# Quarter products paired anew in the attention stage of a vision block, and the second norm's shift moved to the last stage

**Trace summary.** The page is one execution under the profiler, slowest core; times in us unless marked ns, Lnnn a source line. Parts: engine busy times, 40 slices in busy tenths (PEclk is TensorE's granted clock), DMA queues, the critical chain, the costliest instruction groups (busy, mean ns, idle before and its releaser), DMA issues. The chain is left out here.

```text
span 3144.9 us, 109482 instructions
## 1 busy us (share of the span) xinstructions
PE 2878.9 (92%) x42512; PEld 1855.3 (59%) x42512; DVE 2090.1 (66%) x3747; ACT 1990.6 (63%) x3766; POOL 1836.7 (58%) x2039
## 2 busy tenths in 40 slices
PE   7887999999999999999999999999599999999998
PEld 2332566665656565656565666665377777767775
DVE  1223476777777777777777777776366666666665
ACT  2443477777777777777777778776244444444444
POOL 0222476677777777777777777775355555555553
PEclk9998698999999999999999999998799999999999
DMA  5553111111111111111111111111887786877861
GB/s 132 150 143 93 23 44 39 39 45 40 45 41 45 40 45 41 45 40 45 41 45 40 44 41 44 43 42 33 145 140 128 118 136 115 138 129 121 131 105 32
DMA packets 235601, 231.29 MB, mean 74 GB/s; under 512 B 117808, under 2 KB 230448, under 8 KB 232368
## 3 DMA queue, kind: packets, MB, share of 16 engines
q1 hardware_dynamic: 235440, 229.05, 36.9%
HBM read 151.17 MB, written 77.76 MB: 73 GB/s over the span
## 5 line engine op out<-in xcount | busy, mean ns | idle before, releaser
L637 POOL TENSOR_TENSOR kex<-ks,cw 112x294 f32<-112x294 f32 x1024 | 775.5, 788 | 289.9 <-ACT ks L948 289.9
L736 PE MATMUL ps_t<-cw,s 113*98 113x113 f32 x3072 | 408.0, 270 | 102.5 <-ACT s L964 65.7
L736 PEld LDWEIGHTS ps_t<-cw,s 113*98 113x98 f32 x3072 | 294.2, 130 | 268.1 <-ACT s L964 159.1
L971 ACT ACTIVATE pt<-ps_t 98x588 f32<-98x588 f32 x512 | 334.9, 654 | 123.5 <-PE ps_t L736 120.1
L1103 DVE TENSOR_REDUCE mx<-s 113x12 f32<-113x588 f32 x512 | 392.2, 766 | 17.6
L1096 DVE TENSOR_TENSOR s<-ps_s,bias 113x588 f32<-113x588 f32 x512 | 391.7, 765 | 17.2 <-PE ps_s L724 13.1
L751 PEld LDWEIGHTS ps_o<-vs,pt 98*49 98x49 f32 x12288 | 307.7, 127 | 140.2 <-DVE on L1127 72.8
L724 PE MATMUL ps_s<-kex,q 48*49 48x294 f32 x4096 | 378.0, 431 | 1.4 <-issue 1.1
L1350 POOL TENSOR_TENSOR v<-ya 128x448 f32<-128x448 f32 x112 | 106.1, 947 | 450.3 <-PE ps_b L1396 428.7
L964 ACT ACTIVATE s<-s 113x588 f32<-113x588 f32 x512 | 348.2, 680 | 3.4 <-DVE s L1109 3.3
L631 POOL TENSOR_TENSOR s<-s,mx 113x588 f32<-113x588 f32 x256 | 300.2, 1173 | 68.6 <-DVE mx L1103 68.6
(11 more groups left out here) (149 smaller groups left out, 6087.0 us busy)
## 6 DMA issues: line engine op xcount, KB each, us to landing
ya<-y_chunks SPq DMA_DIRECT2D x64, 532.9 KB, 10.0
y_chunks<-y SPq DMA_DIRECT2D x256, 76.1 KB, 1.8
xin<-x_chunks SPq DMA_DIRECT2D x256, 73.5 KB, 2.6
xres<-x_chunks SPq DMA_DIRECT2D x256, 73.5 KB, 2.0
x_chunks<-xo SPq DMA_DIRECT2D x256, 73.5 KB, 1.8
out<-xr SPq DMA_DIRECT2D x32, 588.0 KB, 6.4
yb<-y_chunks SPq DMA_DIRECT2D x96, 177.6 KB, 6.3
xr<-x_chunks SPq DMA_DIRECT2D x32, 514.5 KB, 8.1
```

Source lines behind the costliest of these rows:

```text
L637: ins = pool.tensor_tensor(kex[a][:, win, :, :], ks[:, win, :].unsqueeze(1).to_broadcast([PP, HEADS, N]), w("head").unsqueeze(2).to_broadc ...
L736: mm = pe.transpose(ps_t[0:2 * N, i, j * 2 * BO:j * 2 * BO + QP], s_sb[d][:, i, part], w("ident"))
L971: act.activation(pt[d][:, :, :, :, :].rearrange("q i j u n -> q i (j u) n"), ps_t[0:2 * N, :, 0:HEADS * BO].rearrange("q i (g n) -> q i g ...
```

**Starting point.**

| | us |
|---|---|
| median of the timed runs | 3240.32 |
| the profiled execution's own time | 3146.7 |
| its span | 3144.9 |
| TensorE busy (PE) | 2878.9 (92%) |
| VectorE busy (DVE) | 2090.1 (66%) |
| ScalarE busy (ACT) | 1990.6 (63%) |
| GpSimd busy (POOL) | 1836.7 (58%) |

**Task.**

```python
shortcut = x
h = _layer_norm(x, ln1_g, ln1_b)
h = jnp.roll(h, (-SHIFT, -SHIFT), axis=(1, 2))
xw = _window_partition(h, WS).reshape(-1, N, C)
qkv = xw @ w_qkv + b_qkv
...
q, k, v = (qkv[0] * SCALE, qkv[1], qkv[2])
attn = jnp.einsum('whnd,whmd->whnm', q, k)
...
attn = jax.nn.softmax(attn.reshape(-1, HEADS, N, N), axis=-1)
o = jnp.einsum('whnm,whmd->whnd', attn, v)
...
o = o @ w_proj + b_proj
...
x = shortcut + o
y = _layer_norm(x, ln2_g, ln2_b)
y = jax.lax.conv_general_dilated(y, w_ffn1, (1, 1), 'SAME', dimension_numbers=dn)
y = y * bn1_scale + bn1_shift
y = jax.nn.gelu(y, approximate=False)
y = jax.lax.conv_general_dilated(y, w_ffn2, (1, 1), 'SAME', dimension_numbers=dn)
y = y * bn2_scale + bn2_shift
return x + y
```

**Patch.** The values are computed channel-major by a straight product, like queries and keys. ScalarE copies them out twice over (`value_channels`), and eight transposes turn them to rows; before, 16 products of 8 windows and two images made the rows directly, from an `h` that GpSimd had doubled. Outputs are turned by four transposes of whole duos of windows instead of 16 products with a selecting matrix. Queries and keys are now crossed products. The four-quarter sets become queries with variance, keys with second variance, values with projection, and the two centers. The first norm of a chunk runs one chunk earlier, its second variance one chunk later. The factor of the second norm goes into ScalarE's copy of the centered values; its shift is no longer added but folded into the bias of the feed-forward GELU, with border pixels filled with the negative shift. The lead-in and lead-out of the loop run through `body` with parts left out.

```diff
-            def twice(n):
-
-                pool.wait_ge(h_done, n + 1)
-                if has(n, -1):
-                    pool.wait_ge(v_mm, n)
-                pool.nop(nofuse=True)
-                pool.tensor_copy(h[:, :, 1, :], h[:, :, 0, :]).then_inc(h_twice, 1)
...
             def outputs(n, a):
 
                 pe.wait_ge(o_set, n * 2 + 2)
+                if has(n, -1):
+                    pe.wait_ge(x2_set, n)
+                pe.nop(nofuse=True)
+                for d in range(DUOS):
+                    mm = pe.transpose(ps_k[0:PP, d * 2 * BO:d * 2 * BO + QP],
+                                      on[a][:, d, :, :].rearrange("q i c -> q (i c)")[:, 0:PP], w("ident"))
+                mm.then_inc(ot_mm, 1)
+
+            def queries_and_variance(n):
+
+                if has(n, 1):
+                    pe.wait_ge(h_done, n + 2)
                 if has(n, 2):
-                    pe.wait_ge(k_set, n + 3)
-                for win in range(NWC):
-                    for img in range(2):
-                        mm = pe.matmul(ps_k[BO * img:BO * img + C, win * N:(win + 1) * N], on[a][:, win, :],
-                                       w("pick")[:, img * N:(img + 1) * N], start=True, stop=True)
-                mm.then_inc(ot_mm, 1)
-
...
+                    pe.wait_ge(squared, n + 3)
+                if has(n, -3):
+                    pe.wait_ge(squared2, n - 2)
                 pe.nop(nofuse=True)
                 for i in range(2):
-                    if first:
-                        mq = straight(ps_m[:, 0, :], wqs, h[:, :, 0, :], i)
-                    if second:
-                        mp = crossed(ps_m[:, 1, :], w("wp"), ot, i)
-                if first:
+                    if has(n, 1):
+                        mq = crossed(ps_m[:, 0, :], wqs, h, i)
+                    if has(n, 2):
+                        mv = straight(ps_m[:, 1, :], w("sum"), sq, i)
+                if has(n, 1):
                     mq.then_inc(q_mm, 1)
-                if second:
-                    mp.then_inc(proj_mm, 1)
-
...
+            def keys_and_variance2(n):
+
+                if has(n, 1) and has(n, -2):
+                    pe.wait_ge(ot_set, n - 1)
+                if has(n, 1):
+                    pe.wait_ge(q_set, n + 2)
                 if has(n, -3):
-                    pe.wait_ge(ot_set, n - 2)
+                    pe.wait_ge(squared2, n - 2)
                 pe.nop(nofuse=True)
                 for i in range(2):
-                    mm = straight(ps_k, wks, h[:, :, 0, :], i)
-                mm.then_inc(k_mm, 1)
+                    if has(n, 1):
+                        mk = crossed(ps_k, wks, h, i)
+                    if has(n, -3):
+                        m2 = straight(ps_m[:, 0, :], w("sum"), sq2, i)
+                if has(n, 1):
+                    mk.then_inc(k_mm, 1)
+                if has(n, -3):
+                    m2.then_inc(var2_mm, 1)
+
+            def values_and_projection(n):
+
+                if has(n, 2):
+                    pe.wait_ge(ln_done, n + 3)
+                if has(n, 1):
+                    pe.wait_ge(k_set, n + 2)
+                if has(n, -2):
+                    pe.wait_ge(ot_set, n - 1)
+                pe.nop(nofuse=True)
+                for i in range(2):
+                    if has(n, 1):
+                        mv = straight(ps_m[:, 1, :], wvs, h, i)
+                    if has(n, -2):
+                        mp = crossed(ps_k, w("wp"), ot, i)
+                if has(n, 1):
+                    mv.then_inc(v_mm, 1)
+                if has(n, -2):
+                    mp.then_inc(proj_mm, 1)
 
             def value_rows(n):
 
 
-                pe.wait_ge(h_twice, n + 1)
-                pe.wait_ge(q_set, n + 1)
-                if has(n, -3):
-                    pe.wait_ge(squared2, n - 2)
-                if has(n, 1):
-                    pe.wait_ge(squared, n + 2)
+                pe.wait_ge(vc_set, n + 1)
+                if has(n, -4):
+                    pe.wait_ge(ln2_done, n - 3)
                 pe.nop(nofuse=True)
                 for win in range(NWC):
-                    for img in range(2):
-                        rows = slice(BO * img, BO * img + C)
-                        mm = pe.matmul(ps_m[0:2 * N, img, win * C:(win + 1) * C],
-                                       h[rows, win, :, :].rearrange("c i k -> c (i k)"),
-                                       wvs[rows, img * C:(img + 1) * C], start=True, stop=True)
-                mm.then_inc(v_mm, 1)
...
+                    mm = pe.transpose(ps_m[0:2 * N, win // 4, win % 4 * 2 * BO:win % 4 * 2 * BO + PP],
+                                      vc[:, win, :, :].rearrange("c s k -> c (s k)"), w("ident")[0:PP, 0:PP])
+                mm.then_inc(vt_mm, 1)
+
+            def centers(n, a):
+
+
+                if has(n, 3):
+                    pe.wait_ge(wrapped, n + 4)
+                if has(n, -2):
                     pe.wait_ge(x2_set, n - 1)
+                if has(n, 1):
+                    pe.wait_ge(v_set, n + 2)
+                if has(n, 2):
+                    pe.wait_ge(ln_done, n + 3)
+                if has(n, -3):
+                    pe.wait_ge(ln2_done, n - 2)
                 pe.nop(nofuse=True)
                 for i in range(2):
-                    if first:
-                        mc = straight(ps_m[:, 0, :], w("center"), xin[a][:, :, SHIFT:XP], i)
-                    if second:
+                    if has(n, 3):
+                        mc = straight(ps_m[:, 0, :], w("center"), xin[1 - a][:, :, SHIFT:XP], i)
+                    if has(n, -2):
                         m2 = crossed(ps_m[:, 1, :], w("center"), xo[a], i)
-                if first:
+                if has(n, 3):
                     mc.then_inc(center_mm, 1)
-                if second:
+                if has(n, -2):
                     m2.then_inc(center2_mm, 1)
 
...
             def body(n, m, a, low):
-                before2, before, after, after2 = has(n, -2), has(n, -1), has(n, 1), has(n, 2)
-                scores(n, 0, a)
+                before, now, after = has(n, -1), has(n, 0), has(n, 1)
+                if now:
+                    scores(n, 0, a)
+                queries_and_variance(n)
                 if before:
                     values(n - 1, 0, 1 - a)
                     transposes(n - 1, 3)
-                queries_and_projection(n, after, before2)
-                scores(n, 1, a)
-                if after:
-                    keys(n + 1)
-                centers(n, after2, before2, a)
+                keys_and_variance2(n)
+                if now:
+                    scores(n, 1, a)
                 if before:
                     values(n - 1, 1, 1 - a)
-                scores(n, 2, a)
-                transposes(n, 0)
+                values_and_projection(n)
+                if now:
+                    scores(n, 2, a)
+                    transposes(n, 0)
                 if after:
                     value_rows(n + 1)
-                scores(n, 3, a)
+                if now:
+                    scores(n, 3, a)
+                    transposes(n, 1)
+                centers(n, a)
                 if before:
                     outputs(n - 1, 1 - a)
-                transposes(n, 1)
-                variances(n, after2, before2)
-                transposes(n, 2)
+                if now:
...
+            def value_channels(n):
+                act.wait_ge(v_mm, n + 1)
+                if has(n, -1):
+                    act.wait_ge(vt_mm, n)
+                act.activation(vc[:, :, :, :], ps_m[0:PP, 1, 0:T2].rearrange("c (w k) -> c w k", w=NWC).unsqueeze(2).to_broadcast(
+                    [PP, NWC, 2, N]), ACT.Copy).then_inc(vc_set, 1)
+
...
-                    act.wait_ge(ymul_done, n)
-                act.activation(xc2[:, :], ps_m[0:PP, 1, 0:T2], ACT.Copy)
+                    act.wait_ge(y_set, n)
+                act.activation(xc2[:, :], ps_m[0:PP, 1, 0:T2], ACT.Identity, scale=w("g2"))
                 if has(n, -1):
                     act.wait_ge(var2_mm, n)
-                act.activation(sq2[BO:PP, :], ps_m[0:C, 1, 0:T2], ACT.Square)
-                act.activation(sq2[0:C, :], ps_m[BO:PP, 1, 0:T2], ACT.Square).then_inc(squared2, 1)
...
-            def y_affine(n, a):
-                act.wait_ge(ymul_done, n + 1)
-                act.activation(y[a][:, :, 1:1 + W], y[a][:, :, 1:1 + W], ACT.Identity, bias=w("be2"),
-                               scale=w("g2")).then_inc(y_set, 1)
-
...
             def body(n, m, a, low):
-                before2, before, after, after2 = has(n, -2), has(n, -1), has(n, 1), has(n, 2)
+                before, now, after = has(n, -1), has(n, 0), has(n, 1)
                 if before:
                     exps(n - 1, 3)
-                if after2:
-                    wrap(n + 2, m + 1, a)
+                if has(n, 3):
+                    wrap(n + 3, m + 1 + a, 1 - a)
+                if after:
```

(214 more changed lines are left out.)

150 lines of the change are left out of this document (61 added, 89 removed).

**After the run.** Change in run time: +19.3%.

The changed kernel takes 3831.36 us (median of ten runs, 3824.11 to 3847.47) beside 3250.14 us of the kernel before (ten runs): the ratio is 1.193, 95% interval 1.188 to 1.199. It is slower by 19%. The profiled execution of the changed kernel spans 3825.8 us, against 3144.9 us before; its executions all had a mean clock of 0.777 to 0.790.

What follows compares the result with a forecast made beforehand. TensorE was taken to bound the attention stage: 2.52 - 1.56 - 0.04 = 0.92 us saved a chunk, 118 us over 128 chunks, some 95 us net after waits, giving 3,145 us, range 3,070 to 3,230.

Steps and rivals of the forecast that it cites:

- TensorE sets the pace: Attention stage, 128 chunks: TensorE busy 281 of a steady 300 us, against 238 on ScalarE, the next engine.
- ScalarE and GpSimd get no more work: Per chunk, ScalarE loses a 0.70 us shift and one square, gains a 0.87 us copy; GpSimd loses the doubling of h.
- The work taken off: TensorE, per chunk: 2.52 us of value and output products go, 1.56 and 0.04 us come; gain 0.92 us.
- Its 12 new transposes: TensorE, per chunk: 8 value and 4 output transposes, about half of the 3.12 us that 24 took, so 1.56 us.
- I give about a fifth of the gain back to waits: Values passing TensorE, ScalarE, TensorE and VectorE within one chunk: new waits 0.2 us a chunk, leaving some 95 us net.
- The way named for the other side: TensorE waits for the values' chain every chunk: 1.3 us instead of 0.2; chance of slower by over 1% 0.11.
- the 3,290 us given for this way: Kernel time if the values' chain cost 1.3 us of new waits a chunk, eating the 0.92 us and costing 50 us more.
- The border rows of the feed-forward stage: Start of the feed-forward stage: it waits for its weights before filling these rows, a few microseconds once.

**Why the prediction was wrong.**

The main cause: in the changed order of work TensorE stands idle for 1.8 us in each attention chunk, ahead of the transposes of the third duo's scores (a duo is two of a chunk's eight windows), and in about half of the chunks for up to 1.7 us more, ahead of the products that center the norms. With these waits its granted clock falls from 2.4 to 1.2 GHz for more than half of the time (mean 0.68 to 0.72 in the chunks, 1.00 in the profile of before). A chunk takes 20.0 us, not 14.29, and the kernel 3831 us instead of the 3,145 us forecast.

How much each part is worth: with useless transposes filling the two waits, and nothing else changed, the clock stayed at 1.00 and the kernel took 3320.5 us. From the first chunk's key copy on ScalarE to the last chunk's, 127 chunks later, a chunk took 14.49 us on average before (its first chunks ran at the lower clock too), 15.86 us with the filled waits and 19.81 us in the changed kernel. So the waits, net of the work removed, cost 1.37 us a chunk or 174 us, and the low clock 3.95 us a chunk or 501 us, of 681 us between the two profiled spans: about three quarters of the loss is the clock. Between the timed medians the loss is 581 us, less than between the profiles, the kernel before having had a lower clock in its timed executions (0.905 to 0.956 in twelve of them) than in the profiled one (0.964).

The steps of the prediction in turn:

- That TensorE sets the pace was right, and is why each wait on it counts in full. That ScalarE and GpSimd get no more work was right too (busy 1950.8 against 1990.6 us, and 1664.2 against 1836.7); it was ScalarE's order, not its load, that TensorE came to wait for.
- The work taken off was right in kind and somewhat small in size. The prediction summed it to 0.92 us a chunk. Its 12 new transposes were put at 1.56 us: at the high clock the eight value transposes took 0.93 us (1.59 before for the products they replace) and the four output transposes 0.60 (0.93 before). With both waits shortened by moving one step on ScalarE and two on VectorE, a chunk at the high clock took 13.55 us, 1.25 us of it idle, so 12.3 us of work; before it was 14.29 - 0.82 = 13.5. The gain is there once the order lets it through: that kernel took 3154 us, a ratio of 0.989 to the one before.
- The step that failed: "I give about a fifth of the gain back to waits", about 0.2 us a chunk. In a chunk at the high clock the waits measured 1.68 + 1.88 = 3.56 us against 0.82 before, so 2.7 us more. The term was set as a share of the gain, where the changed order of each engine's steps could have been followed: ScalarE's exponential of the third duo stands behind four steps that wait for the centers, and TensorE has only four transposes between the centers and the transposes that need this exponential. From durations of the kernel before (0.5 us for each such step, 0.68 for the exponential, 0.13 for a transpose) an estimate of that wait is 2.0 + 0.7 - 0.5 = 2.2 us; 1.88 us were measured.
- The way named for the other side, TensorE waiting in every chunk for the values' path over four engine steps, was the wait ahead of the centers: VectorE read the transposed values three steps late, and with its order altered this wait shrank to at most 0.6 us. The prediction's 1.3 us for it is near the 1.0 us on average and 1.68 us at most that were measured where it came. The exponential was not seen, and the 3,290 us given for this way stopped at the length of the waits.
- The term that was missing, and that makes the size of the loss: the clock. The sum took TensorE's durations at the high clock for granted and so put the clock at nothing; it cost 501 us. The kernel before with only its own exponential moved behind three more steps, a single wait of 1.84 us a chunk and no other change, took 4131 us at a mean clock of 0.62 in the chunks, against 3270 us: the waits, not the new products, bring the clock down.
- The border rows of the feed-forward stage, which now wait for weights, were put at a few microseconds: TensorE's idle time ahead of the feed-forward stage was 23.5 us against 32.0 before, and the stage itself took 901.4 against 902.5 us. Nothing of the loss lies there.

The Trainium skill, "TensorE: Matmul & The Clock Gate", section "What's actually happening", says of TensorE's clock that "the default state is throttled, and activity releases the throttle". The traces agree in part: the clock was 1.00 with the waits filled by useless work and fell with the waits left in, but in one chunk of the changed kernel it also stayed at 0.50 through some 17 us in which TensorE was never idle. The same page of the Trainium skill, section "HAM oscillation — how this bites in real kernels", describes a kernel that waits in every iteration and starts each one at the low clock. There a transfer is waited for; here other engines are, for less than 2 us, and most chunks but not all fall to the low clock.

What stays open: how short a wait has to be to leave the clock alone, and why the same wait of 1.88 us was followed by a fall of the clock in most chunks and not in others. With waits of 0.47 and 0.60 us in a chunk the mean clock was 0.89 in some stretches and 0.98 in others; the kernel before, with 0.30 and 0.52 us, held 1.00 through most of its profiled execution and ran at a lower mean clock in twelve others. No run isolates that.

**What to carry to other kernels.**

Where TensorE sets the pace, write down for each of its waits, in the new order of every engine, what the releasing engine must finish first; a step placed behind evacuations of a later product is the one to look for. A wait of under 2 us once per iteration can cost several times its length (here 861 us, of which at most 197 are the length), because the granted clock falls with it, so look at the granted clock before comparing busy times. Useless work in the place of a suspected wait tells the price of the clock from the price of the wait's length.

**What the runs showed of the hardware.**

In one chunk of the changed kernel the clock stayed at 0.50 for some 17 us of unbroken work after idle stretches of 1.68 and 1.88 us; the stay at the low clock, far longer than the waits, makes the cost. The same 1.88 us passed without a fall two chunks later. In the kernel before with one wait of 1.84 us put in, a chunk took 1200 / 54 = 22.2 us, longer than in the changed kernel with its two waits (20.0 us); there the clock was 0.50 for up to 48 us at a time (from 684 to 732 us, with one wait in between). And adding 26 transposes a chunk to a kernel limited by TensorE made it 511 us faster.
